# Score products of two heads a matmul against score products of one head a matmul

### What does this kernel compute?

```python
# x: (8, 256, 128, 128) float32; n = 128 * 128 pixels, 8 heads of d_k = 32
xs  = group_norm(x), as (b, n, c)
q   = proj(xs + pos, Wq, bq)            # (b, heads, n, 32)
k   = _ln(proj(xs + pos, Wk, bk), gK, bK)
v   = _ln(proj(xs, Wv, bv), gV, bV)
scores = jnp.einsum('bhnd,bhne->bhde', k, v) / n     # 32 x 32 a head
out = jnp.einsum('bhnd,bhde->bhne', q, scores)
out = _ln(out + out, g_ln, b_ln)
y = x + out, back in the layout of x
```

### Which lines change?

Before, one matmul has 64 stationary and 64 moving columns, which is two neighbouring heads; four of them serve a tile, and they alternate between two column tiles of 64. After, one matmul has 32 stationary and 32 moving columns, one head; eight serve a tile, sixteen a pair, and they go round four column tiles of 32. What is accumulated in the used blocks is the same. Nothing else is changed.

```diff
-TWO = 2 * DK
...
                 for t in range(2):
                     if p == PAIRS - 1:
                         pe.wait_ge(last_scaled, t + 1)
-                    for b in range(HEADS // 2):
-                        at = slice(b % 2 * TWO, (b % 2 + 1) * TWO)
-                        mm = pe.matmul(s_ps[b // 2][at, at], kv[q][:, t, C + b * TWO:C + (b + 1) * TWO],
-                                       kv[q][:, t, b * TWO:(b + 1) * TWO],
+                    for h in range(HEADS):
+                        at = slice(h % 4 * DK, (h % 4 + 1) * DK)
+                        mm = pe.matmul(s_ps[h // 4][at, at], kv[q][:, t, C + h * DK:C + (h + 1) * DK],
+                                       kv[q][:, t, h * DK:(h + 1) * DK],
                                        start=False, stop=False, skip_group_check=True)
                 mm.then_inc(scored, 1)
```

### What does the profiler show before the change?

How to read it: one execution, slowest core, us unless ns; L and a number is a source line. 1 busy time by engine, 2 the same in 40 slices (tenths; PEclk the granted TensorE clock), 3 DMA queues, 4 the chain that set the end, 5 groups by cost and what they waited for, 6 DMA issues and landing times.

```text
span 397.7 us, 7937 instructions; the slowest of 8 cores (395.6 to 397.7 us)
## 1 busy us (share of the span) xinstructions
PE 343.0 (86%) x2932; PEld 225.1 (57%) x2932; DVE 317.5 (80%) x702; ACT 291.7 (73%) x581; POOL 239.6 (60%) x256
## 2 busy tenths in 40 slices
PE   2521366999999999999999999989999999999981
PEld 2411122455555555555555555547899999999971
DVE  0888887798878878788787887885888889888883
ACT  1043996699888888888888655631799999999991
POOL 1542365378676776767767656540166667766792
PEclk9955566899999999999999999999999999999997
DMA  7999993255555555555555555568589999999635
GB/s 204 326 325 325 323 323 88 42 102 96 78 85 80 90 85 76 86 78 89 85 79 87 78 89 85 78 161 230 158 236 304 276 305 305 300 300 292 219 141 184
DMA packets 40230, 68.54 MB, mean 172 GB/s; under 512 B 2656, under 2 KB 19552, under 8 KB 40192
## 3 DMA queue, kind: packets, MB, share of 16 engines
q1 hardware_dynamic: 40144, 67.92, 68.8%
q0 software_dynamic: 48, 0.13, 0.1%
HBM read 51.13 MB, written 16.90 MB: 171 GB/s over the span
## 4 chain that ended last, share of the span: by engine, by line
PE 51%; ACT 22%; DMA 14%; DVE 5%; issue 4%; SPq 2%; POOL 0%; DVEq 0%
DMA x_image<-x_dram 14%; PE ps L1077 14%; PE ps L1079 13%; PE ps L1078 13%; ACT sq L864 10%; ACT kv L890 10%; PE ps L1107 9%; ACT ostd L861 2%; DVE orstd L631 1%; SPq L354 1%; DVE obn L623 1%; PE ps L1062 1%; DVE sq L618 0%; DVE kv L533 0%; PE ps L1126 0%
## 5 line engine op out<-in xcount | busy, mean ns | idle before, releaser
L523 DVE TENSOR_TENSOR kv<-ps,kvtab 128x992 f32<-128x992 f32 x63 | 74.9, 1191 | 35.2 <-PE ps L1079 34.4
L1077 PE MATMUL ps<-wkv_hi,x_image 128*128 128x496 f16 x256 | 97.3, 380 | 6.5 <-POOL x_image L971 6.5
L1078 PE MATMUL ps<-wkv_lo,x_image 128*128 128x496 f16 x256 | 96.7, 378 | 0.0
L1079 PE MATMUL ps<-wkv_hi,x_image 128*128 128x496 f16 x256 | 96.6, 377 | 0.0
L810 ACT ACTIVATE sq<-kv 128x992 f32<-128x992 f32 x63 | 64.9, 1031 | 37.6 <-DVE kv L523 36.2
L547 DVE TENSOR_REDUCE ssum<-sq 128x32 f32<-128x992 f32 x63 | 71.1, 1130 | 0.0
L1126 PE MATMUL ps<-sq,x_image 128*128 128x256 f16 x256 | 69.8, 273 | 0.2 <-DVE sq L602 0.2
L1127 PE MATMUL ps<-sq,x_image 128*128 128x256 f16 x256 | 69.8, 273 | 0.0
L1128 PE MATMUL ps<-sq,x_image 128*128 128x256 f16 x256 | 69.8, 273 | 0.0
L987 POOL TENSOR_TENSOR kv<-kv,factor 128x512 f32<-128x512 f32 x63 | 66.0, 1048 | 4.9
L993 POOL TENSOR_TENSOR x_image<-x_image,kv 128x1024 f32<-128x1024 f32 x23 | 54.2, 2357 | 22.9 <-ACT kv L890 22.5
(11 more groups left out here) (144 smaller groups left out, 485.7 us busy)
## 6 DMA issues: line engine op xcount, KB each, us to landing
x_image<-x_dram SPq DMA_DIRECT2D x57, 512.0 KB, 11.3
kvtab<-vrow_dram SPq DMA_DIRECT2D x64, 248.0 KB, 5.8
y_dram<-x_image SPq DMA_DIRECT2D x23, 512.0 KB, 6.2
kv<-x_dram SPq DMA_DIRECT2D x4, 512.0 KB, 8.2
y_dram<-kv SPq DMA_DIRECT2D x4, 512.0 KB, 5.9
kvtab<-x_dram SPq DMA_DIRECT2D x3, 512.0 KB, 5.8
y_dram<-kvtab SPq DMA_DIRECT2D x3, 512.0 KB, 5.1
y_dram<-x_image SPq DMA_DIRECT2D x4, 256.0 KB, 4.1
```

What stands on the lines that cost most here:

```text
L523: dve.tensor_tensor(kept_places(kv[q][:]), heads(kv_ps[p % KVPS]), heads(kvtab[p % TABR][:, :, 0:KV]), ALU.add).then_inc(kv_evac, 1)
L1077: pe.matmul(out, hi(c, g)[:, px], wkv_hi[:, c, :], start=c == 0, stop=False)
L1078: pe.matmul(out, hi(c, g)[:, px], wkv_lo[:, c, :], start=False, stop=False)
L1079: return pe.matmul(out, lo(c, g)[:, px], wkv_hi[:, c, :], start=False, stop=c == CH - 1)
```

### How fast was the old version?

| | before |
|---|---|
| time, median of 3 | 399.78 us (399.64 to 399.95) |
| profiled execution | 399.47 us, span of its slowest core 397.7 us |
| PE busy (matmul) | 343.0 us, 86% of the span |
| PEld busy (weight load) | 225.1 us, 57% |
| DVE busy | 317.5 us, 80% |
| ACT busy | 291.7 us, 73% |
| POOL busy | 239.6 us, 60% |
| granted TensorE clock, 100 to 290 us | 1.00 |

### What did the forecast say?

The prediction took TensorE to bound the first pass: products falling from 0.96 to 0.77 us a block, with 0.22 us around them staying, save 0.2 us, over 32 blocks 6 us, giving 394 us, range 386 to 420.

### Faster or slower?

Faster: a run takes 3.1% less time than it did.

The changed kernel takes 387.93 us, median of 4 (three of them 386.54 to 388.46, with a median of 387.40), against 399.77 us for the kernel before on the same chip. The ratio is 0.969, with a 95% interval of 0.966 to 0.972: 3.1% faster, some 12 us. One run of the changed kernel, at 411.73 us with a lower granted clock on cores of one die, is left out of the ratio, as such runs are in the experiments, where one kernel's 391.3 us is the median of the two runs that are left. The profiled pair of executions reads 388.46 us against 399.47 us, 11.0 us apart.

What follows compares the result with a forecast made beforehand.

Steps and rivals of the forecast that it cites:

- Where the change acts: First pass: TensorE is the limit, VectorE idles 34.4 us for it, so a block's saving passes almost whole into the time.
- What the array does: Score blocks: loads and products run tile-parallel near streaming; after the change a record streams 27 ns over four tiles, 7 ns each.
- I expect issue, not streaming, to bind, at about 12 ns: Score products after the change: 64 x 12 = 0.77 us a block against 0.96, 0.2 us saved, 6 us over 32 blocks.
- break even at 15 ns: Score blocks: with twice the records, 64 a block, the change neither gains nor loses at 15 ns a record.
- The 8 ns named as the best case: Score products: at 8 ns a record instead of 12, the saving would be 14 us.
- What stays around a block: Around each block's products, where loads stop for 0.41 us as the array changes tiling: about 0.22 us, unchanged.
- The feared other side: Score products: 30 ns is already near the issue rate; at 25 ns a record about 420 us; slower overall had chance 0.43.
- The variant of a least occupation of a tile: Score products: a minimum occupation of each tile gives about 15 ns a record and no change; the same time had chance 0.09.

### Why was the prediction right in direction and wrong in size?

**Where the change acts: right.** The forecast was that the first pass is bound by TensorE and that what a block of score products (those of two pairs of tiles, which stand together; 32 blocks in all) saves comes out of the time almost whole. VectorE's idle time behind TensorE fell by 10.9 us, from 34.4 to 23.5, the profiled executions differ by 11.0 us, and the period of the blocks shrank by 0.39 us, exactly what one block shrank by (1.18 to 0.79 us).

**What the array does: right, and it is the main cause.** The forecast read from the kernel before that loads and products of different column tiles overlap, and that both sides stood near their streaming bound (53 ns for 64 columns, 27 for 32, by a load of 64 columns that takes 138 ns and one of 6 that takes 90). The cause of the gain is that four column tiles stream side by side where two did, while each product streams half the columns: twice the records (a matmul shows as two) start 9.0 ns apart instead of 30, so 64 of them take 0.57 us where 32 took 0.96. Both halves are needed. With the same products (32 stationary and 32 moving columns) on only two of the four tiles, a record took 16.1 ns and the kernel 402.62 us against 401.06 for the kernel before on the same chip, 0.5% slower (0.3% to 0.6%). With 32 stationary and 64 moving columns on four tiles it was 14.0 ns and 399.47 us. With 32 moving columns but 64 stationary ones on two tiles it was 29.2 ns and 429.82 us, 13.1 ns a record more than with 32 stationary ones on two tiles, which is 0.82 ns a column for the loads. A page of the Trainium skill, TensorEngine Tiling (Array Packing), under Key Properties, says that different tiles can load weights and multiply in parallel; the trace agrees, with 8.6 ns between the starts of loads of which each has 27 ns of columns.

**The step that failed: "I expect issue, not streaming, to bind, at about 12 ns".** This term was mis-sized. A record measured 9.0 ns, 2.3 ns above the 6.7 ns that 32 columns stream on four tiles, so issue does not bind at 12 ns. The change would break even at 15 ns; the forecast counted on 3 ns less than that, and the chip gave 6. In the sum: 64 x 9.0 = 0.57 us and not 0.77, 0.39 us saved a block and not 0.2, and over 32 blocks 12.5 us and not 6. The 12 ns had no row behind it. The row that was there, 30 ns measured where 53 / 2 = 26.7 stream, put the extra above streaming at 3 ns, and with it the estimate would have been 6.7 + 3 = 10 ns, 0.64 us of products a block, 0.32 us saved and about 390 us. The 8 ns named as the best case, 14 us, was nearer than the number chosen. The direction was no firm call either: 0.48 stood on faster and 0.43 on slower. What makes up the last 2.3 ns stays open: on two tiles a tile is free again after 2 x 16.1 = 32 ns, which over four tiles would be 8 ns, so some 1 ns comes from something else, and an issue limit of about 9 ns is not excluded.

**What stays around a block: right.** About 0.22 us of each block, put down to the array's change of tiling, were to stay. They are 0.22 us after, and 0.20 to 0.23 in every variant, with the same 0.41 us without loads. That it is the change of tiling that costs them no run isolated; they depend neither on the width nor on the number of the tiles.

**The feared other side: did not happen.** An issue limit of 25 ns a record would have made 420 us. Records start 9.0 ns apart, so there is no such limit for products on different column tiles. The same page of the Trainium skill, TensorEngine Tiling (Array Packing), under Instruction Overhead, gives a matmul some 60 cycles of overhead and advises against taking the tiling factor from a dimension that is already small. At the granted clock of 1.00, which is the 2.4 GHz level, 60 cycles are 25 ns, an estimate by that page; this trace does not agree where the next products go to other tiles. The variant of a least occupation of a tile, 15 ns and no change, is excluded by the same 9.0 ns.

**Where the 1 us between the sum and the profile went.** 32 x 0.39 is 12.5 us, and the first to the last score product shortened by 11.2 us. The first 29 blocks keep the period, and their 28 distances save 10.9 us. Behind them the pass gains only 0.3 us (11.9 to 11.6 us to the last product), since the products of the last pairs wait for GpSimd's scaling, 1.3 us before and 1.5 us after. This is read from the two timelines, and no run isolated it.

### What carries over to other kernels?

Cost a small matmul on column tiles for each side: columns of the load and columns of the product, each times its ns a column, divided by the tiles in use; take the larger, add the small extra that a row of the kernel already shows, and multiply by the records. Narrowing one side alone can lose, since the count of records doubles while the other side sets the pace: here it cost 7%. Spread consecutive matmuls over all tiles, and before the next such step look at what delivers the operands: here a block's scaling on GpSimd ends 3.2 us ahead of it in the steady part, but the last pairs already wait 1.5 us. The formula was checked at the full granted clock (1.00) alone, on float32 products of one kernel.

### What did the runs show of the hardware?

- A tile's turn (ns a record times tiles) is 36 ns on four tiles and 32 on two for 32 stationary and 32 moving columns, of which 27 stream, and 58 to 60 ns for 64 stationary columns on two tiles, of which 53 stream. The extra is 5 to 9 ns a turn, so halving the width does not halve the turn. Whether the tile or the issue of records makes this extra is not shown.
- With 32 stationary and 64 moving columns on four tiles the turn is 56 ns, 3 ns above streaming, so the extra is smaller where only the moving side is wide. Why is not shown.
- A product of 32 stationary and 32 moving columns for one head, followed by another on the same tile, costs only 1.5 ns more a record (10.5 against 9.0) than going round the four tiles, far less than the 14 ns or more that were expected if products wait in turn.
- What surrounds a block of such products, between products on the full array, is 0.20 to 0.23 us in all six kernels, with 0.41 us without loads.
